# In batch 1 of a sparsemax attention, VectorE in place of GpSimd subtracts the first threshold

### What does this kernel compute?

```python
def sparsemax(z):                       # z: 32 scores of one row and head
    z_sorted = -jnp.sort(-z, axis=-1)
    cum = jnp.cumsum(z_sorted, axis=-1)
    support = 1.0 + k * z_sorted > cum
    ...
    tau = (cum_sel - 1.0) / k_sup
    return jnp.maximum(z - tau, 0.0)

scores = jnp.einsum('blhe,bshe->bhls', queries, keys)   # 16 heads
A = sparsemax(scale * scores)
out = jnp.einsum('bhls,bshd->blhd', A, values)
...
x = x + layernorm(attention(layernorm(x)))
x = x + layernorm(experts(layernorm(x)))
```

### Which lines change?

In the four groups of batch 1 the subtraction of the first threshold leaves GpSimd's list and enters VectorE's, as the first operation of each turn of the loop: directly behind the check of batch 0 for group 4, behind the threshold of the turn before for groups 5 and 6, and behind the group maximum that follows this threshold for group 7. Operands, result and semaphore are the same. Batch 0 keeps GpSimd's subtraction.

```diff
 @block.gpsimd
             for i in range(GB, NG):
                 g = i - GB
-                subtract(i, 1)
                 if g > 0:
                     roots(1, g - 1)
                 if i + 2 < NG:
 @block.vector
+            def subtract(i, b):
+                v.wait_ge(cum, i * 3 + 3)
+                v.tensor_tensor(d3, scores_at(i, b), tau[:, :].rearrange("p (h t) -> p h t", h=NH).unsqueeze(3)
+                                .broadcast_to(rows), ALU.subtract).then_inc(diff, 1)
+
             def count(i, marks):
 ...
             for i in range(GB, NG):
 
                 g = i - GB
+                subtract(i, 1)
                 if g > 1:
                     output_statistics(g - 1)
                 if i + 2 < NG:
```

### Where does the old version spend its time?

The page is one execution under the profiler, slowest core; times in us unless marked ns, Lnnn a source line. Parts: engine busy times, 40 slices in busy tenths (PEclk is TensorE's granted clock), DMA queues, the critical chain, the costliest instruction groups (busy, mean ns, idle before and its releaser), DMA issues. The chain is left out here.

```text
span 567.1 us, 7124 instructions
## 1 busy us (share of the span) xinstructions
PE 421.5 (74%) x2151; PEld 280.8 (50%) x2151; DVE 318.7 (56%) x1160; ACT 232.6 (41%) x413; POOL 161.4 (28%) x241
## 2 busy tenths in 40 slices
PE   4856656568699586899987867699676787878770
PEld 3522322245466363688964645244222266767660
DVE  4699999879869774151446121243211137586662
ACT  2236575444767645575545331000000003354553
POOL 3133536717482822133302000100000002234241
PEclk9998787879799986999998788599877779999897
DMA  5381100101102235340534426299999970012112
GB/s 147 102 284 39 37 15 23 37 2 38 37 1 66 75 121 170 128 133 2 177 120 148 136 87 222 102 389 388 392 394 397 374 232 3 2 37 75 38 65 84
DMA packets 42286, 75.39 MB, mean 133 GB/s; under 512 B 1670, under 2 KB 36108, under 8 KB 38156
## 3 DMA queue, kind: packets, MB, share of 16 engines
q1 hardware_dynamic: 41192, 73.76, 37.7%
q10 hardware_dynamic: 1060, 1.22, 0.7%
HBM read 66.58 MB, written 8.39 MB: 132 GB/s over the span
## 5 line engine op out<-in xcount | busy, mean ns | idle before, releaser
L993 PE MATMUL bank<-Wz,yT 128*128 128x512 f32 x128 | 70.1, 699 | 28.9 <-DVE top L1530 27.5
L993 PEld LDWEIGHTS bank<-Wz,yT 128*128 128x128 f32 x128 | 27.7, 226 | 64.4 <-issue 57.1
L1530 DVE MAX8 top<-bank 128x8 f32<-128x32 f32 x512 | 51.5, 178 | 1.7 <-ACT arena L679 1.7
L1015 PE MATMUL bank<-heads 128*128 128x128 f32 x256 | 38.7, 300 | 16.3 <-ACT heads L701 15.5
L924 ACT ACTIVATE d<-d 128x32 f32<-128x32 f32 x16 | 3.7, 229 | 107.1 <-DVE d L1864 107.1
L1397 PE MATMUL bank<-scr,work 128*128 128x256 f32 x128 | 32.9, 415 | 16.6 <-ACT work L935 16.6
L1015 PEld LDWEIGHTS bank<-heads 128*128 128x128 f32 x256 | 35.3, 212 | 19.1 <-ACT heads L701 17.6
L519 POOL TENSOR_SCALAR veps<-mv 128x4 f32<-128x4 f32 x24 | 5.7, 237 | 110.2 <-DVE mv L1459 93.2
L1397 PEld LDWEIGHTS bank<-scr,work 128*128 128x128 f32 x128 | 25.9, 207 | 22.3 <-ACT work L935 18.5
L1027 PE MATMUL bank<-aWo,hoT 128*128 128x256 f32 x128 | 36.1, 406 | 0.0
L623 POOL TENSOR_TENSOR work<-work 128x512 f32<-128x512 f32 x16 | 16.6, 1060 | 62.9 <-DVE work L1927 62.9
(11 more groups left out here) (255 smaller groups left out, 922.9 us busy)
## 6 DMA issues: line engine op xcount, KB each, us to landing
x<-in_L_ffn_e_W_dram SPq DMA_DIRECT2D x8, 1024.0 KB, 13.9
scr<-in_L_ffn_e_W_dram SPq DMA_DIRECT2D x8, 1024.0 KB, 10.4
work<-in_L_ffn_e_W_dram SPq DMA_DIRECT2D x8, 1024.0 KB, 13.7
arena<-in_L_ffn_e_W_dram SPq DMA_DIRECT2D x6, 1024.0 KB, 11.3
xin<-in_L_attn_query_dram SPq DMA_DIRECT2D x8, 512.0 KB, 4.1
x<-in_L_attn_query_dram SPq DMA_DIRECT2D x1, 4096.0 KB, 16.5
out_dram<-x SPq DMA_DIRECT2D x8, 512.0 KB, 3.2
scr<-in_L_ffn_e_Wg_dram SPq DMA_DIRECT2D x4, 1024.0 KB, 11.5
```

The lines of the kernel that those rows point to most:

```text
L993: mm = pe.matmul(bZ[t % 2][:, :], yT[:, c, t * P:(t + 1) * P], Wz[:, c, :], start=(c == 0), stop=(c == C - 1))
L1015: mm = pe.matmul(psH[:, m * P:(m + 1) * P], bdh[:, n % TG, half, :], aT[:, n % 2, (2 * m + half) * P:(2 * m + half + 1) * P], start=(half ...
L1530: mx = v.max(top[:, h * TG + t, :], bZ[t % 2][:, h * NS:(h + 1) * NS])
```

### How long did it take before?

| | |
|---|---|
| three runs | 566.48, 570.88, 570.63 us; median 570.63 |
| profiled execution: time, span | 568.81 us, 567.1 us |
| mean granted TensorE clock | 0.881 |
| PE busy | 421.5 us (74%) |
| DVE (VectorE) busy | 318.7 us (56%), 1160 instructions |
| ACT (ScalarE) busy | 232.6 us (41%) |
| POOL (GpSimd) busy | 161.4 us (28%), 241 instructions |

### Did it help?

Slower: a run takes 0.68% more time than it did.

The changed kernel takes 571.6 us (median of 20 runs, 569.83 to 574.28), the kernel before, in 20 runs beside it, 568.88 us (563.81 to 571.13): 2.7 us more by the medians, a ratio of 1.0068 with a 95% interval of 1.0045 to 1.0090. That is slower, by less than 1%. The ratios in this document compare fast runs only (here all 40 runs are), while the medians take in all runs, so the two can differ. The means, 571.88 and 568.04 us, lie 3.8 us apart: by the interval the slowdown is 2.6 to 5.1 us, and the difference of the medians stands at its lower end. The kernel before had been given with 570.63 us from three runs; 20 runs put it 1.75 us lower.

A forecast was written before the change was run, and what follows sets the result against it. No single engine was taken to limit batch 1; hand-overs between VectorE, ScalarE and TensorE were. Terms -3.04 + 2.29 + 2.29 gave +1.54 us, passed on by later stages; the forecast was 571.8 us, between 566.5 and 576.0.

The forecast's parts named there:

- the sum: Batch 1, groups 4 to 7 together: -3.04 + 2.29 + 2.29, about +1.5 us, with nothing counted for groups 6 and 7.
- The check of batch 0: VectorE, during group 4: GpSimd's subtraction holds the check's first instruction (3.21 us, twin 0.17); without it the check ends 3.04 us earlier.
- Group 4: VectorE's new subtraction gives back 2.29 of 3.04 us, leaving -0.75; ScalarE's clamp moves behind it, first heads copy stays near 119.35.
- Group 5: VectorE has no gap, so 2.29 us more precede the output statistics; roots and normalization wait: +1.54 us in all.
- The rival's fear: Check not held by GpSimd, +4.6 us; subtraction beside GpSimd's products 3.64 for 2.29, +1.35; 576.6 us; slower by over 1%: 0.07.
- Group 6: VectorE idles 3.26 us for ScalarE's copy of the output, and the subtraction's 2.29 us go into that.
- Group 7: Clamp's 3.65 us wait for GpSimd's subtraction goes, output statistics come 2.29 later, normalization sits where it sat; nothing counted.
- Later stages pass on: Behind batch 1: later stages pass on the +1.5 us, since the experts' weights are fetched behind the same chain.

### Why the prediction came out as it did

The prediction gave 571.8 us, and 571.6 were measured, but the nearness is partly luck. It started from a time of the kernel before, 570.63 us from three runs, that 20 runs put at 568.88. Its sum was 1.5 us more, and its figure stands 1.2 above that start, without a word on the 0.3 between them. The rise measured is 2.7 us between the medians and 3.8 between the means (ratio 1.0068, interval 1.0045 to 1.0090). A start too high and a rise too small made up for each other. What the sum said of batch 1 came out nearly in size; a stretch behind batch 1, which grew by 1.3 us or more, was missing from it, and group 7 was set at nothing.

**The main cause.** The slowdown has two parts of about the same size in the trace. The first is the order of VectorE's list: the moved subtraction stands ahead of the output statistics, from which GpSimd takes its roots (the factors of the normalization) and ScalarE then normalizes. ScalarE waits for that chain in group 5, and with the change in group 7 too, and from batch 0's last threshold to the flag that closes the check of batch 1 the changed kernel takes 1.53 us longer. With the subtraction of group 5 done three times this grew by 2.95 us more and the kernel took 575.0 us, 3.4 above the change. The second part lies behind that flag: the output projection of batch 1 is reached 1.28 us later still, with TensorE at a granted clock of 0.73 in place of 0.80. The slowdown as a whole hangs on the moves of groups 5 and 7. With these two put back on GpSimd, and 4 and 6 left on VectorE, the kernel took 568.5 us, a ratio of 0.9984 (0.9954 to 1.0014). With group 5 alone moved the ratio was 1.0090 (by the medians 2.1 us more), with group 7 alone 1.0036 (2.2 us more). But with only group 5 put back the kernel still took 572.3 us (ratio 1.0065), no less than with the whole change, although its batch 1 was 1.0 us shorter. So the order of the list is shown as a cause of the part inside batch 1, and what brings the part behind it is not.

**The check of batch 0: right.** The prediction read the check's first instruction, 3.21 us for 128x4 numbers, as held up by GpSimd's subtraction, since the same instruction takes 0.17 us at the end of batch 1. Without GpSimd's subtraction it took 0.17, and with only group 4 moved 0.17 again. The Trainium skill, page "SBUF — State Buffer", section "Who interferes with whom", says that VectorE in its two-port modes and GpSimd exclude each other for a whole instruction, the one that issues first going first; the trace agrees as far as it shows, with VectorE's instruction ending at 114.34 and GpSimd's 3.64 us at 114.31.

**Group 4: right.** VectorE's subtraction, forecast at 2.29 us, took 2.29, and used the gain up. ScalarE's clamp came 2.6 us later, as said, and its first copy of the heads 0.6 us earlier. The kernel with only this group moved had the time of the kernel before (ratio 1.0001, 0.9973 to 1.0028).

**Group 5: right in place and nearly in size.** It was to start the normalization 1.54 us later; counted from the last threshold of batch 0 it started 1.26 us later (the check gave back 3.4 us in place of 3.0, and the subtraction took 2.45 us in place of 2.29). The rival's fear that a subtraction beside GpSimd's products would take 3.64 us was hardly put to the test: VectorE's began 0.30 us before the products ended.

**Group 6: right.** The subtraction was to go into VectorE's idle time. The wait ahead of the statistics shrank from 3.26 to 1.72 us, and the normalization of that group was 1.1 us late, no more than group 5 had left it.

**Group 7: a step that failed.** The prediction set the lost wait of the clamp, 3.65 us, against statistics 2.29 us later and counted nothing. The trace shows the normalization of group 7 1.51 us late, 0.4 more than the 1.1 that group 6 handed on, and with this group alone moved 0.82. The clamp did come sooner, and in the kernel before the normalization had followed it without a wait; with the change it waits 1.81 us for GpSimd's roots. These were no longer behind GpSimd's subtraction; instead they came behind VectorE's later statistics, and so fell beside VectorE's comparison of 1.23 us, where their second instruction took 1.08 us in place of 0.23. It reads as the hold of the check the other way round, with VectorE first; no run takes the comparison away. In the length of batch 1 little of this is left: ScalarE's first normalization behind the flag of batch 1 is 1.22 us late, hardly more than group 6 had handed on. By the whole time, group 7 alone costs 0.5 to 3.6 us (ratio 1.0036, 1.0008 to 1.0063).

**"Later stages pass on" the sum: right as far as it went, with 1.3 us or more missing.** What batch 1 lost reached the end, as the kernel with three subtractions in group 5 showed. But between the flag of batch 1 and the first addition of the output projection the changed kernel took 17.29 us where the kernel before took 15.99 to 16.01 in four traces, at a granted clock of 0.73 in place of 0.80. With the 1.53 us of batch 1 this makes 2.8. That part was not in the sum. Seen from ScalarE the split is 1.2 and 1.6, as 0.3 us of the 1.53 is a pause of VectorE between the check and its flag, for which ScalarE does not wait.

**What stays open.** Why this stretch falls to the lower clock isn't settled. It came in six of seven kernels with some of the groups moved and in no trace of the kernel before, but also in the trace of the kernel with only group 4 moved, whose time is that of the kernel before within 0.28%. In all eleven traces it goes with a wait of TensorE ahead of its first products over the heads: 3.08 to 3.23 us where the clock fell, 2.87 to 3.01 where it did not. So tenths of a microsecond ahead of it go with 1.3 to 1.6 us behind, but no run sets that wait by itself, and it stays a coincidence of rows until one does. With groups 4, 6 and 7 moved the kernel took 3.0 us more by the medians (ratio 1.0065), of which its trace shows 1.7 in the two stretches. And batch 1 took 108.5 us with groups 4 and 6 moved, with group 7 moved and with 4, 6 and 7 moved, close to the 107.9 to 108.3 of the kernel before, so that what group 7 costs shows in the whole times and in the start of its normalization, but not in the length of batch 1. That most of group 7's cost is the clock and not the order is a rival that these runs do not exclude. So the split of the slowdown between the order and the clock is known to about 1.3 us, the parts do not simply add, and of the 3.8 us between the means about one stands in neither stretch.

### What carries over to other kernels?

Before work is moved to another engine, look at what stands behind it in that engine's list and who waits for it: the same 2.3 us cost nothing in place of a hold that went away (group 4) or in front of idle time (group 6), and were a delay in front of statistics that two other engines wait for (group 5). A wait that shrinks is a gain only until the next wait behind it takes over. A tiny instruction that takes microseconds, as here, can be a sign that another engine holds it; its twin elsewhere in the trace gives its free price, and the hold can come back with the roles exchanged. Differences of 0.5% need a base from many runs and several traces.

### What did the runs show of the hardware?

A second hold between VectorE and GpSimd, not foreseen, is the one in GpSimd's roots: an instruction of GpSimd over 128x4 numbers took 1.08 us beside VectorE's comparison of 128x2048 (197.23 in the changed kernel) and 0.23 without it, in the same group of the kernel before. It was already there in group 5 of the kernel before, where the last of the roots took 1.11 us, beside the comparison, for the 0.20 it takes elsewhere:

```profile
145.01 1.23 DVE L1557 TENSOR_SCALAR above<-d 128x2048 bf16<-128x2048 f32 x1 [1.73 <-ACT d L684]
145.19 1.11 POOL L524 TENSOR_TENSOR shift<-shift,rstd 128x4 f32<-128x4 f32 x1
```

TensorE's clock: in the timeline of the changed kernel, and then of the kernel before, behind the flag of batch 1: eight products over the heads, then eight and four transposes.

```profile
231.86 1.16 PE L1014 MATMUL bank<-heads 128*128 128x128 f32 x8 [3.12 <-ACT heads L700]
232.86 1.65 PE L1052 MATMUL bank<-ident,work 128*128 128x128 f32 x8
234.30 1.06 PE L1004 MATMUL bank<-ident,scr 128*128 128x128 f32 x4
```

```profile
229.35 1.16 PE L1015 MATMUL bank<-heads 128*128 128x128 f32 x8 [2.98 <-ACT heads L701]
230.35 1.12 PE L1053 MATMUL bank<-ident,work 128*128 128x128 f32 x8
231.30 0.60 PE L1005 MATMUL bank<-ident,scr 128*128 128x128 f32 x4
```

The same four transposes take 1.06 us at 1.2 GHz and 0.60 at 2.4. Right before, TensorE had done the same work and waited 3.12 and 2.98 us. Small as this difference is, it holds in all eleven traces: the five whose clock stayed up waited 2.87 to 3.01 us there, the six whose clock fell 3.08 to 3.23, and the eight products of 128x512 ahead of the wait had taken 5.94 to 6.09 us in the five and 5.72 to 5.87 in the six.
